# Output projection in three float32r products one product later, and decay spread by 128 rows filled up with zeros

## What was changed

The output projection becomes three float32r products of split values, twelve matmuls a chunk. ScalarE makes the high part of y in one instruction, VectorE the low part (low_y). w_out is scaled by norm_w and split once, in block 0. out_proj now stands behind fc2 of its chunk step, that of chunk 3 in the next block. finish_a and finish_b, which add the result to the residual, move accordingly, and so does finish on GpSimd. sel_b and partsT get 128 rows, of which 24 hold values and the rest zeros. Left out are the list of semaphores and the removed inner copies of finish_a and finish_b.

```diff
@@ -116,13 +116,12 @@
         split_w = sa("split_w", [P, at[-1]], F32R)
         z_r, c_r, fc1_r = (split_w[:, at[q]:at[q + 1]].rearrange("p (a k n) -> p a k n", a=2, k=KD)
                            for q in range(len(SPLIT)))
-        late = sa("late", [P, (KF + DI // P) * DM])
-        fc2_s = late[:, 0:KF * DM].rearrange("p (k n) -> p k n", k=KF)
-        wout_s = late[:, KF * DM:].rearrange("p (k n) -> p k n", k=DI // P)
+        fc2_s = sa("fc2_s", [P, KF, DM])
+        wout_r = sa("wout_r", [P, 2, DI // P, DM], F32R)
         split_h = sa("split_h", [P, 2 * KD * TB], F32R)
         hr = split_h[:].rearrange("p (a k n) -> p a k n", a=2, k=KD)
         win_s = sa("win_s", [P, KD, XBD + P])
-        sel_b = sa("sel_b", [3 * NH, NH, P], BF16)
+        sel_b = sa("sel_b", [P, NH, P], BF16)
         ident_b = sa("ident_b", [P, P], BF16)
         ident4 = sa("ident4", [P, CH, P])
         a_neg = sa("a_neg", [P, NH])
@@ -145,7 +144,7 @@
 
         dtw = sa("dtw", [P, 14, CH, NH])
         parts = sa("parts", [P, CH, 3, NH], BF16)
-        partsT = sa("partsT", [3 * NH, CH, P], BF16)
+        partsT = sa("partsT", [P, CH, P], BF16)
         pwd = sa("pwd", [P, 2, CH, NH])
         dec = sa("dec", [P, CH, JH])
         L = mid[:, KF * TB:].rearrange("p (h t) -> p h t", h=NH)
@@ -156,6 +155,7 @@
 
         raw = mid[:, KF * TB:KF * TB + KD * sum(SPLIT)]
         made = mid[:, NH * P:NH * P + KD * (SPLIT[0] + SPLIT[1])]
+        wout_w = mid[:, 3 * NH * P:3 * NH * P + DI // P * DM].rearrange("p (k n) -> p k n", k=DI // P)
         two = lambda ap: ap.rearrange("p (k n) -> p k n", k=KD)
         z_w, c_w, fc1_w = (two(raw[:, o:o + KD * n]) for o, n in (
             (0, DI), (KD * DI, DI - P), (KD * (2 * DI - P), INTER)))
@@ -169,7 +169,7 @@
         yg = sa("yg", [P, DI])
         ygn = sa("ygn", [P, DI])
         rr = sa("rr", [P, 4])
-        ynT = sa("ynT", [P, DI // P, P])
+        yn_r = sa("yn_r", [P, 2, DI], F32R)
         ub = sa("ub", [P, DM])
         o = sa("o", [P, DM])
         st3 = sa("st3", [P, 6])
@@ -435,8 +436,15 @@
 
             def out_proj(i, c):
                 pe.wait_ge(ynt_ready, i * 4 + c + 1)
+                pe.wait_ge(ynl_ready, i * 4 + c + 1)
+                if i == 0 and c == 0:
+                    pe.wait_ge(wo_hi, DI // P)
+                    pe.wait_ge(wo_lo, DI // P)
                 for k in range(DI // P):
-                    mm = pe.matmul(OB[c % 2][:, 0:DM], ynT[:, k, :], wout_s[:, k, :], start=False, stop=(k == DI // P - 1))
+                    t = slice(k * P, (k + 1) * P)
+                    pe.matmul(OB[c % 2][:, 0:DM], yn_r[:, 0, t], wout_r[:, 0, k, :], start=False, stop=False)
+                    pe.matmul(OB[c % 2][:, 0:DM], yn_r[:, 0, t], wout_r[:, 1, k, :], start=False, stop=False)
+                    mm = pe.matmul(OB[c % 2][:, 0:DM], yn_r[:, 1, t], wout_r[:, 0, k, :], start=False, stop=(k == DI // P - 1))
                 mm.then_inc(o_done, 1)
 
             def xbd_of(n, c):
@@ -482,6 +490,8 @@
                 for c in range(2, CH):
                     pe.wait_ge(xb_ready, i * 4 + c - 1)
                     xbd_of(i, c)
+                if i > 0:
+                    out_proj(i - 1, CH - 1)
                 pe.wait_ge(lo_ready, i + WEIGHT_SPLITS + 1)
                 pe.wait_ge(hi_ready, i + WEIGHT_SPLITS + 1)
                 for j in range(1, JH):
@@ -532,7 +542,6 @@
                     pe.matmul(X[(f + 1) % 2][:, :], sel_b[:, f, :], partsT[:, :, :].rearrange("p c t -> p (c t)"),
                               start=True, stop=True).then_inc(bc_done, 1)
                 pe.wait_ge(s_fc2, 16)
-                pe.wait_ge(s_wout, 16)
                 pe.wait_ge(gelu_ready, i * 8 + 6)
                 scores(i, 0, 0)
                 pe.wait_ge(gelu_ready, i * 8 + 7)
@@ -580,8 +589,6 @@
                             yT(i, c - 1)
                         scores(i, c + 1, 0)
                         scores(i, c + 1, 1)
-                        if c > 0:
-                            out_proj(i, c - 1)
                     if c == 0:
                         pe.wait_ge(gelu_ready, i * 8 + 8)
                     if c >= 2:
@@ -589,6 +596,8 @@
                     for k in range(KF):
                         mm = pe.matmul(OB[c % 2][:, 0:DM], gT[:, k, c * P:(c + 1) * P], fc2_s[:, k, :],
                                        start=(k == 0), stop=False)
+                    if 0 < c < CH - 1:
+                        out_proj(i, c - 1)
 
                 if i < NB - 1:
                     pe.wait_ge(hst_ready, i * 2 + 4)
@@ -598,7 +607,7 @@
                 if i < NB - 1:
                     pe.wait_ge(o_used, i * 4 + 3)
                     ct_of(i + 1, 0)
-                out_proj(i, 3)
+            out_proj(NB - 1, CH - 1)
 
 
             def turn_block(n):
@@ -827,12 +836,13 @@
             norm(0, 0)
             dve.wait_ge(s_cs, 16)
             dve.wait_ge(s_sel, 16)
-            dve.tensor_copy(sel_b[:, :, :].rearrange("p h m -> p (h m)"), sel_f).then_inc(dve_init, 1)
+            dve.wait_ge(pool_init, 2)
+            dve.tensor_copy(sel_b[0:3 * NH, :, :].rearrange("p h m -> p (h m)"), sel_f).then_inc(dve_init, 1)
             dve.tensor_copy(ident_b[:], ident).then_inc(dve_init, 1)
             for c in range(CH):
                 dve.tensor_copy(ident4[:, c, :], ident).then_inc(dve_init, 1)
             dve.memset(S[:], 0.0).then_inc(dve_init, 1)
-            dve.memset(partsT[:, :, 0:1], 0.0).then_inc(dve_init, 1)
+            dve.memset(partsT[:], 0.0).then_inc(dve_init, 1)
             dve.wait_ge(aneg_ready, 1)
             dve.tensor_scalar(a_neg[:], a_neg[:], -1.0, None, ALU.mult).then_inc(dve_init, 1)
             dve.tensor_scalar(keep[:], cs[:, C_KEEP:C_KEEP + NB], -1.0, None, ALU.mult).then_inc(dve_init, 1)
@@ -854,10 +864,17 @@
                 dve.tensor_copy(cT[:, j, :], W[j % 3][:, :]).then_inc(ct_ready, 1)
 
             def split(src, made, parts_, n):
+                split_made(src, made, n)
+                split_low(src, made, parts_, n)
+
+            def split_made(src, made, n):
 
                 cols = src.shape[2]
                 dve.tensor_tensor(made.bitcast(I32), src.bitcast(I32), high[:].unsqueeze(2).broadcast_to([P, KD, cols]),
                                   ALU.bitwise_and).then_inc(made_ready, 1)
+
+            def split_low(src, made, parts_, n):
+
                 dve.wait_ge(made_ready, n + 1)
                 dve.tensor_tensor(parts_[:, 1], src, made, ALU.subtract).then_inc(lo_ready, 1)
 
@@ -880,6 +897,31 @@
                     dve.tensor_scalar(vv[n % 2][:, c, :], xa[:, t, :], mvf[:, t, 0:1], rsf[:, t:t + 1],
                                       ALU.subtract, ALU.mult).then_inc(vf_ready, 1)
 
+            def finish_a(i, c):
+
+                t = i * CH + c
+                ch.link(dve.tensor_scalar(ub[:], xa[:, t, :], mv1[:, t, 0:1], rs1[:, t:t + 1],
+                                          ALU.subtract, ALU.mult))
+                ch.link(dve.tensor_tensor(ub[:], ub[:], rw[:, R_FB:R_FB + DM], ALU.add))
+                dve.wait_ge(o_done, i * 4 + c + 1)
+                dve.tensor_tensor(o[:], OB[c % 2][:, 0:DM], ub[:], ALU.add).then_inc(o_used, 1)
+                dve.wait_ge(o_used, i * 4 + c + 1)
+                ch.link(dve.bn_stats(st3[:], o[:]))
+                dve.bn_aggr(mv3[:], st3[:]).then_inc(st3_ready, 1)
+
+            def finish_b(i, c):
+                t = i * CH + c
+                dve.wait_ge(r3_ready, i * 4 + c + 1)
+                ch.link(dve.tensor_scalar(ub[:], o[:], mv3[:, 0:1], r3[:, 1:2], ALU.subtract, ALU.mult))
+                ch.link(dve.tensor_tensor(xa[:, t, :], xa[:, t, :], ub[:], ALU.add))
+                ch.link(dve.bn_stats(stf[:, c, :], xa[:, t, :]))
+
+            def low_y(i, c):
+
+                dve.wait_ge(ynt_ready, i * 4 + c + 1)
+                dve.tensor_tensor(yn_r[:, 1, :], (X[0] if c < 3 else W[2])[:, :], yn_r[:, 0, :].bitcast(F32),
+                                  ALU.subtract).then_inc(ynl_ready, 1)
+
             for i in range(NB):
                 for c in range(2, CH):
                     take_xbd(i, c)
@@ -889,6 +931,8 @@
                 ch.link(dve.tensor_tensor(V[0], xbd[:, :, 2 * XB:XBD],
                                           rw[:, R_DTB:R_DTB + NH].unsqueeze(1).broadcast_to([P, CH, NH]), ALU.add))
                 dve.scalar_tensor_tensor(V[1], V[0], -1.0, V[0], ALU.mult, ALU.min).then_inc(na_ready, 1)
+                if i > 0:
+                    finish_a(i - 1, CH - 1)
                 take_ct(i, 1)
                 dve.wait_ge(e_ready, i + 1)
                 dve.tensor_scalar(V[3], V[2], 1.0, None, ALU.add).then_inc(w1_ready, 1)
@@ -898,6 +942,8 @@
                 ch.link(dve.tensor_tensor(V[6], V[4], V[5], ALU.add))
                 ch.link(dve.reciprocal(V[7], V[6]))
                 ch.link(dve.tensor_tensor(V[8], V[2], V[7], ALU.mult))
+                if i > 0:
+                    finish_b(i - 1, CH - 1)
```

(48 more changed lines are left out.)

## The program it belongs to

```python
zxbcdt = hs @ W_in                                  # z, xb, B, C, dt
dt = softplus(dt + dt_bias); A = -exp(A_log)
dA = exp(dt * A)                                    # the decay
state = state * dA_t + (dt_t * x_t) * B_t           # token by token
y_t = einsum('bhpn,bhn->bhp', state, C_t)
y = y + D * xh
yg = y * silu(z)
yn = yg * rsqrt(mean(yg * yg, -1) + EPS) * norm_w
attn = yn @ W_out                                   # 512 -> 256
mlp = gelu(hs @ fc1_w + fc1_b) @ fc2_w + fc2_b      # 256 -> 1024 -> 256
x = x + layernorm(attn + mlp + hs)
...                                                 # feed-forward with experts
```

## The kernel as it stood

| | |
|---|---|
| time, median of 3 | 986.75 us |
| profiled execution | 986.97 us, span 985.2 us |
| granted clock of TensorE, mean | 0.981 of full speed |
| TensorE matmul busy | 911.2 us (92%), 4568 instructions |
| TensorE weight load busy | 692.3 us (70%) |
| VectorE busy | 621.9 us (63%) |
| ScalarE busy | 379.0 us (38%) |
| GpSimd busy | 486.8 us (49%) |
| chain that ended last | PE 85%, DVE 7%, ACT 4% |

### Its profile

The page is one execution under the profiler, slowest core; times in us unless marked ns, Lnnn a source line. Parts: engine busy times, 40 slices in busy tenths (PEclk is TensorE's granted clock), DMA queues, the critical chain, the costliest instruction groups (busy, mean ns, idle before and its releaser), DMA issues.

```text
span 985.2 us, 13847 instructions
## 1 busy us (share of the span) xinstructions
PE 911.2 (92%) x4568; PEld 692.3 (70%) x4569; DVE 621.9 (63%) x1335; ACT 379.0 (38%) x841; POOL 486.8 (49%) x639
## 2 busy tenths in 40 slices
PE   2899999999999999999999999799979999999980
PEld 2668768768768768867867767578857777777760
DVE  5577777777777777777776767678723333233486
ACT  1622622622622632532532532371123333333265
POOL 1157257256257256257157237301347777777343
PEclk9999999999999999999999999899999999999995
DMA  8200000000000000000000011061332322223586
GB/s 269 86 1 1 1 1 1 1 1 1 1 1 1 1 1 1 1 1 1 0 1 2 0 31 37 25 177 39 118 123 93 105 101 102 101 101 105 200 242 205
DMA packets 36790, 56.13 MB, mean 57 GB/s; under 512 B 4648, under 2 KB 27016, under 8 KB 36480
## 3 DMA queue, kind: packets, MB, share of 16 engines
q1 hardware_dynamic: 26843, 31.98, 10.2%
q0 software_dynamic: 7056, 19.28, 6.0%
q10 hardware_dynamic: 2836, 4.18, 1.3%
HBM read 34.98 MB, written 20.45 MB: 56 GB/s over the span
## 4 chain that ended last, share of the span: by engine, by line
PE 85%; DVE 7%; ACT 4%; DMA 1%; issue 1%; POOL 1%; SPq 0%; DVEq 0%; ACTq 0%; POOLq 0%
PE W L725 9%; PE W L452 8%; PE W L453 6%; PE W L454 6%; PE Y L567 6%; PE W L590 6%; PE O L590 5%; PE Y L778 3%; PE O L778 3%; PE I L547 3%; PE O L439 3%; PE W L439 3%; PE X L445 2%; PE X L532 2%; ACT ynT L1303 2%; PE O L670 2%
## 5 line engine op out<-in xcount | busy, mean ns | idle before, releaser
L926 DVE TENSOR_TENSOR_SCAN mid<-X,ident 128x512 f32<-128x512 f32 x64 | 78.3, 1224 | 48.7 <-PE X L532 48.7
L725 PE MATMUL W<-w_s,he_sh 128*128 x300 | 101.5, 460 | 1.7 <-ACT he_sh L1389 1.7
L1545 POOL DMA_INDIRECT xl<-normed_x,gidx x75 | 73.6, 982 | 31.6 <-issue 20.4
L1559 POOL DMA_INDIRECT routed_y<-ob,sidx x72 | 71.1, 988 | 27.2 <-issue 19.2
L1163 DVE TENSOR_TENSOR he_sh<-he_sh,W 128x176 f32<-128x176 f32 x74 | 25.1, 339 | 87.7 <-ACT he_sh L1380 84.2
L452 PE MATMUL W<-split_h,split_w 128*128 128x512 f32 x176 | 77.3, 439 | 3.3 <-ACT split_h L1268 3.3
L1310 ACT ACTIVATE ygn<-yg 128x512 f32<-128x512 f32 x32 | 20.2, 630 | 139.0 <-POOL yg L1514 139.0
L725 PEld LDWEIGHTS W<-w_s,he_sh 128*128 128x128 f32 x300 | 56.7, 190 | 22.2 <-issue 2.4
L1504 POOL TENSOR_TENSOR S<-S,dec 128x512 f32<-128x512 f32 x32 | 33.3, 1039 | 77.6 <-PE I L547 77.5
L453 PE MATMUL W<-split_h,split_w 128*128 128x512 f32 x176 | 69.8, 396 | 0.0
L454 PE MATMUL W<-split_h,split_w 128*128 128x512 f32 x176 | 69.1, 392 | 0.0
(11 more groups left out here) (285 smaller groups left out, 2261.5 us busy)
## 6 DMA issues: line engine op xcount, KB each, us to landing
yl<-routed_y SPq DMA_DIRECT2D x32, 256.0 KB, 3.6
xa<-x SPq DMA_DIRECT2D x8, 512.0 KB, 3.5
out<-xa SPq DMA_DIRECT2D x32, 128.0 KB, 2.8
w_s<-w SPq DMA_DIRECT2D x1, 2816.0 KB, 9.5
shared_y<-yst SPq DMA_DIRECT2D x10, 256.0 KB, 2.1
sl<-shared_y SPq DMA_DIRECT2D x20, 128.0 KB, 4.1
normed_x<-v SPq DMA_DIRECT2D x4, 512.0 KB, 3.2
normed_x<-hs_sh SPq DMA_DIRECT2D x4, 512.0 KB, 2.8
```

Source lines behind the costliest of these rows:

```text
L725: mm = pe.matmul(bk[:, 0:w], xT[:, k, :], w12_s[:, k, cols], start=(k == 0), stop=(k == KD - 1))
L926: dve.tensor_tensor_scan(L[:, h, :], X[(h + 1) % 2][:, :], ident4[:, :, :].rearrange("p c t -> p (c t)"), 0.0, ALU.mult, ALU.add).then_inc ...
L1545: pool.indirect_dma_start(xl[:, n % XL, :], None, xn_dram, column(gidx, min(n, SJ - 1))).then_inc(s_g[n % XL], 16)
L1559: pool.indirect_dma_start(yr_dram, column(sidx, n), ob[:, n % 4, :], None).then_inc(s_sc[n % 4], 16)
```

## On the chip

Change in run time: -1.2%.

The changed kernel takes 976.73 us (median of 4 runs, 976.36 to 976.96). The kernel before, run again beside it, came to 988.41 us over 4 runs (986.25 to 990.18); over all runs of this study it lies near 988.5. The ratio is 0.9884, with a 95% interval of 0.9863 to 0.9905: faster by 1.2%, or 11.7 us. The forecast was 969 us, within 957 to 983; the direction and the range held, the gain was two thirds of what was forecast.

A forecast was written before the change was run, and what follows sets the result against it. TensorE was taken to bound the part that changes, so its saved time comes off unless another engine makes it wait. 986.75 - 12 - 3 - 16 + 13 + 1 = 969.8 us; forecast 969 us, between 957 and 983.

The forecast's parts named there:

- filling of the 24 rows to 128: Spreading matmul in the fc1 loop: full 128 rows return 0.25 us of 0.29 us in 64 turns, 16 us off.
- Matmuls and hidden waits: Output projection: twelve shorter matmuls save 0.4 us a chunk, 12 us; running behind fc2 in chunks 0 and 1, 3 us.
- the forecast's way to slower: 24 rows not the cost, twelve matmuls held by weight loads (15 us more): near 1012 us; slower given 0.06.
- New waits: VectorE: finish_b ahead of t2 delays it about 1.5 us, and next block's hsT in 7 blocks; some 13 us back.
- chunk 2: Within the new waits: a little waiting at this chunk, counted in the some 13 us back.
- Splitting w_out in block 0: Splitting the output projection's weights in the first block costs 1 us.

## Afterwards

### Why the prediction was right in direction and range, and too fast by 8 us

**The main cause of the gain is the filling of the 24 rows to 128.** The prediction said: the 0.29 us that a turn of the fc1 loop takes beyond seven matmuls at 0.23 us sit around the 24-row matmul that spreads the decay and come back, 0.25 us in 64 turns, 16 us. The turn went from 1.90 to 1.62 us. The filling alone made the old kernel 17.0 us faster (971.52 us against 988.53), and taking it out of the changed kernel cost 14.0 us (990.77 against 976.73). With 64 rows instead of 24 the turn was still 1.90 us, so it isn't a matter of how many rows are missing. What costs is the change between matmuls over different numbers of rows: the 64-row matmul of the scores starts 0.31 us behind a 24-row one and 0.32 us behind a 128-row one, but 0.01 us behind a 64-row one. The Trainium skill states in "TensorEngine Tiling (Array Packing)", section Key Properties, that changing the tiling mode drains the TensorE. The traces agree with it in that only such a change costs; going to fewer rows and back took 0.29 us here. That the time goes into a drain is the skill's statement, and no run shows it apart.

**The new output projection brought nothing in the order in which it stands; without the filling it took 990.77 us, 0.3% more than the kernel before.** With the two orders on VectorE and GpSimd turned as told below, it is worth 8.4 us beside the filling alone (963.17 against 971.52 us). The prediction set 12 us for the matmuls and 3 us for hidden waits against 13 us of new waits and 1 us for the weights. Term by term:

- Matmuls and hidden waits, forecast 15 us, came to some 13, and that is in part luck, as both terms were off. The sum took 12 matmuls at 0.115 us, 1.4 us a chunk in place of 1.83. They do follow each other after 0.12 us, but the first behind a float32 one takes 0.31 us, so a chunk takes 1.61 us. By the starts of the matmuls the four chunks of a block gained 0.22, 0.22, 0.23 and 0.11 us: some 6 us in all, not 12. Some 7 us, not 3, came from what stands around them, the wait for the transposed y and the changes from one kind of matmul to another. In chunks 0 and 1 a step from the scores to the next state product went from 6.59 us (222.34 to 228.93) to 6.03 us (146.28 to 152.31). With 0.23 and 0.32 us around chunks 3 and 2 that is 1.67 us a block, 13.4 us in 8 blocks. The weight loads of 0.19 us, on which the forecast's way to slower rested, overlap and hold nothing up.
- New waits, forecast 13 us, came to 12 ahead of hsT (the next block's transposed input), by the mechanism named: finish_b, the end of the residual sum, now stands ahead of t2, the sum of y, on VectorE and moved it 1.5 us behind Y, and hsT with it. TensorE then waited 1.65 to 1.7 us in each of 7 blocks. None came at chunk 2, for which the forecast had kept 2.5 us. With finish_b behind t2 alone the kernel took 968.97 us, 7.8 us less. It wasn't 12 because finish_b then delayed the mean and variance of chunk 2 (mv), behind which GpSimd made the scale of y. With that order turned as well it took 963.17 us. So the waits are a matter of order on VectorE and GpSimd, and not of a chain that the faster matmuls had laid bare.
- In a steady block both sides cancel: 74.89 us with the new output projection alone, 74.87 without it.

**The steps of the sum that failed** are, beside the two sizes above, these:

- Splitting w_out in block 0 was set at 1 us. VectorE's four operations wait 2.39 us for ScalarE's and hold up the first scan. From the first spreading matmul of block 0 to its state product the kernel with the filling alone takes 13.59 us (44.51 to 58.10), the changed one 15.24 (46.09 to 61.33): 1.65 us.
- The last block had no term. From its last fc2 to the second part the changed kernel loses 2.0 us of its lead (15.1 us at fc2, 13.15 behind the last output projection). TensorE's last transposes wait 2.60 us for the scaled y, not 0.99, which is 1.6 us; the other 0.35 us come behind them, where low_y stands in series. With both orders turned that wait is 0.91 us.
- The clock had no term. At the start TensorE came out of an idle time of 3.3 us in both kernels and stayed at 1.2 GHz until 36.3 us and not 33.4, 1.3 us. The second part took 353.0 against 350.0 us with unchanged code; the clock in two of its stretches was lower, 0.89 against 1.00 in the last one before the loop over the experts. That leaves a lead of 10.2 us at the end of these two executions; the medians are 11.7 us apart.
- The old kernel itself had a median of 988.41 us when it was run again, 1.7 us above the 986.75 us from which the forecast counted.

The lower clock is at least in part the state of two single executions and not the change. At the start the changed kernel's own trace is the exception: with the filling alone the stretch at 1.2 GHz ended at 33.2 us, with the filling undone at 34.1, with finish_b behind t2 at 34.7, and with both orders turned there was none, though TensorE had been idle for 3.3 us there too. In the second part the old kernel's trace is the exception: it took 352.4 us with the filling alone, whose output projection is the old one, and 353.1 to 353.4 us in the four others, which have the new one. Runs of one and the same kernel differ as much: with both orders turned it ran from 961.32 us at 0.981 to 965.24 us at 0.974, and the old one from 984.67 us at 0.985 to 990.33 us at 0.978. All four runs of the changed kernel lay at 0.974 to 0.977; whether the change has a share in that is open.

### What to carry to other kernels

In a stream of full matmuls, look at the distance from start to start around one that uses part of the rows: if it is longer than a matmul's own, fill its operands with zeros to the rows of its neighbours, here 128. That cost a memset more and a larger one at the start, and the last of the eight in a block gained nothing, as its neighbour had 64 rows. When matmuls are made shorter at the price of work on other engines, read which chain from them hands TensorE its next operand, and put the new work behind that chain; here two changes of order were worth 13.6 us (976.73 to 963.17; some 11 to 12 when runs at like clocks are compared), as much as the whole change. A gain that is summed over steady blocks still has to pass the first block and the tail, which here took some 4 us of it, and single executions differ by several us with the clock: read the clock in both traces before subtracting one from the other.

### What the runs showed that was not expected

- 64 rows cost the same as 24: a turn of 1.90 us with either, and 1.62 with 128 rows; but a 64-row matmul behind a 64-row one costs nothing more.
- With 24 rows the next weights were loaded 0.31 us behind those of the spreading matmul (198.41 and 198.72 us); with 128 rows 0.01 us behind (194.94 and 194.95). In both cases the weights of the spreading matmul itself are loaded only as it starts, where float32r loads run ahead, and yet with 128 rows nothing is lost in the turn.
- The first float32r matmul behind the float32 ones of fc2 is followed after 0.31 us, the others after 0.12.
